# First attention of a four-layer graph network: scores issued two pairs of steps ahead on TensorE, two small operations one step later

### What is the reference?

```python
score = jnp.einsum('ehd,ehd->eh', K[src], Q[dst]) * scale
score = jnp.exp(jnp.clip(score, -5.0, 5.0))[..., None]
msg = V[src] * score
wV = jax.ops.segment_sum(msg, dst, num_segments=N)
Z = jax.ops.segment_sum(score, dst, num_segments=N)
return (wV / (Z + 1e-06)).reshape(N, D)
...
h = x + h_attn
mean = jnp.mean(h, axis=0)
...
return (h - mean) * jax.lax.rsqrt(var + 1e-05) * bn_gamma + bn_beta
```

### Which lines change?

TensorE issues the scores of four steps before the loop instead of two, and in the loop the scores of steps it + 3 and it + 4 instead of it + 1 and it + 2, ahead of the weighted sums of it - 1 and it. ScalarE's store of the spread reciprocals and VectorE's normalising stand after step 9 of the next group instead of after step 8. The banks (two pairs), the 7 buffers, and the places of all other small operations (store of denominators after step 3, columns after 3, invert after 4, widen after 5, spread after 7) stay.

```diff
             pe.wait_ge(qkv0[3]["a"], 34)
-            scores(0)
-            scores(1)
+            for it in range(4):
+                scores(it)
             pe.wait_ge(s_cev, 4)
             degrees(0, False)
             for it, (g, pr, c, i) in enumerate(steps0):
                 if i % 2 == 0:
                     continue
-                for n in (it + 1, it + 2):
+                for n in (it + 3, it + 4):
                     if n < len(steps0):
                         scores(n)
                 weighted(it - 1)
...
                 if g >= 1 and i == 5:
                     widen(g - 1)
-                if g >= 1 and i == 8:
+                if g >= 1 and i == 9:
                     store_spread(g - 1)
...
                 if g >= 1 and i == 4:
                     invert(g - 1)
-                if g >= 1 and i == 8 and g + 1 < len(groups0):
+                if g >= 1 and i == 9 and g + 1 < len(groups0):
                     normalise(g - 1)
```

### What did one profiled run look like?

The page is one execution under the profiler, slowest core; times in us unless marked ns, Lnnn a source line. Parts: engine busy times, 40 slices in busy tenths (PEclk is TensorE's granted clock), DMA queues, the critical chain, the costliest instruction groups (busy, mean ns, idle before and its releaser), DMA issues. The chain is left out here.

```text
span 1422.0 us, 19818 instructions
## 1 busy us (share of the span) xinstructions
PE 1306.8 (92%) x8064; PEld 732.4 (52%) x8064; DVE 851.2 (60%) x1417; ACT 518.2 (36%) x882; POOL 536.5 (38%) x244
## 2 busy tenths in 40 slices
PE   5999979999999679998999999959998999999998
PEld 3656753332323255554444444545445777767775
DVE  6898867878787794003412243371117878888885
ACT  5117863434344340011001211161015656665664
POOL 0000000455555455563455553545204444444443
PEclk9999999999999979999999999979999999999999
DMA  7579999211100311102211113111708687787740
GB/s 209 193 236 328 328 333 323 41 3 2 2 3 2 87 14 2 3 2 89 61 3 2 2 2 105 3 3 2 189 33 203 135 183 170 178 183 175 176 106 23
DMA packets 103925, 147.07 MB, mean 103 GB/s; under 512 B 72985, under 2 KB 73615, under 8 KB 101297
## 3 DMA queue, kind: packets, MB, share of 16 engines
q1 hardware_dynamic: 32911, 144.35, 36.9%
q0 software_dynamic: 70720, 1.06, 5.0%
q10 hardware_dynamic: 195, 0.27, 0.1%
HBM read 86.24 MB, written 59.05 MB: 102 GB/s over the span
## 5 line engine op out<-in xcount | busy, mean ns | idle before, releaser
L654 POOL DMA_INDIRECT edge_weights<-mem x170 | 362.4, 2132 | 616.9 <-DMA edge_weights<-mem 616.7
L400 PE MATMUL ps<-mem 128*128 128x417 f32 (+2 forms) x816 | 319.5, 551 | 7.8 <-ACT mem L1437 2.6
L1562 POOL TENSOR_TENSOR mem<-mem 125x1250 f32<-125x1250 f32 x40 | 148.7, 3718 | 253.0 <-ACT mem L1654 253.0
L400 PEld LDWEIGHTS ps<-mem 128*128 128x128 f32 (+1 forms) x816 | 157.1, 194 | 156.7 <-issue 150.3
L469 PE MATMUL ps<-mem 125*128 125x417 bf16 (+1 forms) x1080 | 206.5, 353 | 7.0 <-ACT mem L206 2.1
L469 PEld LDWEIGHTS ps<-mem 125*128 125x128 bf16 x1080 | 105.8, 98 | 107.7 <-issue 12.8
L1654 ACT ACTIVATE mem<-mem 125x1250 f32<-125x1250 f32 x80 | 108.2, 1353 | 127.9 <-DVE mem L1698 127.8
L1698 DVE CUSTOM_DVE_ANT_0 mem<-ps,mem 125x1251 f32<-125x1251 f32 x80 | 113.6, 1458 | 40.8 <-PE ps L1574 33.6
L999 ACT ACTIVATE mem<-ps 125x834 f32<-125x834 f32 (+1 forms) x120 | 98.4, 862 | 100.5 <-PE ps L894 100.5
L1053 DVE TENSOR_TENSOR mem<-mem 125x834 f32<-125x834 f32 (+1 forms) x120 | 123.3, 1028 | 4.1
L894 PE MATMUL ps<-mem 64*125 64x417 f32 (+1 forms) x480 | 104.2, 546 | 11.4 <-issue 6.8
(11 more groups left out here) (161 smaller groups left out, 1295.8 us busy)
## 6 DMA issues: line engine op xcount, KB each, us to landing
edge_weights<-mem SPq DMA_DIRECT2D x12, 4072.0 KB, 44.2
mem<-edge_weights SPq DMA_DIRECT2D x10, 4375.0 KB
mem<-edge_keys_row SPq DMA_DIRECT2D x10, 1062.5 KB, 5.6
mem<-edge_weights SPq DMA_DIRECT2D x10, 507.8 KB
mem<-in_x SPq DMA_DIRECT2D x10, 448.0 KB
edge_masks<-mem SPq DMA_DIRECT2D x10, 305.2 KB
mem<-edge_masks SPq DMA_DIRECT2D x10, 273.4 KB
edge_weights<-mem POOLq DMA_INDIRECT x170, 3.6
```

What stands on the lines that cost most here:

```text
L400: last = nc.tensor.matmul(bank(u)[:, 0:right.shape[-1]], left, right, start=(j == 0), stop=(j == len(pairs) - 1))
L654: pool.indirect_dma_start(table, bass.IndirectOffsetOnAxis(ap=widx[:, t:t + 1], axis=0), wsum[:, t, :], None, compute_op=ALU.add).then_inc ...
L1562: nc.gpsimd.tensor_tensor(p, p, weights[i % 2][:, :, 2 * pr + 1], ALU.mult).then_inc(s_wp, 1)
```

### How fast was the old version?

| | |
|---|---|
| median of 3 runs | 1431.11 us (1424.3 to 1431.81) |
| profiled execution, its own time | 1423.87 us |
| its span | 1422.0 us |
| PE, DVE, ACT busy over the span | 92%, 60%, 36% |
| scores L894 first to last start | 204.9 to 479.5 us |
| 305 to 330 us (of 25): PE, DVE, ACT busy | 23.51, 20.92, 10.71 us |
| granted PE clock in each 25 us from 230 to 480 us | 1.00 |

### What did the forecast say?

TensorE was taken to bound the first attention. Eleven groups at plus 2.2 us (24 us) and 4 us in group 0 made 28 us on a base of 1424 to 1432 us: 1456 us, range 1443 to 1466.

### What happened to the run time?

Change in run time: +1.0%.

The changed kernel takes 1438.86 us (median of 9 runs, 1438.01 to 1446.45) against 1426.01 us for the kernel before (9 runs, 1419.10 to 1431.81). The ratio is 1.010, with a 95% interval of 1.0078 to 1.0123: 13 us slower. The profiled execution was the slowest of the nine, 1446.45 us.

What follows compares the result with a forecast made beforehand.

Steps and rivals of the forecast that it cites:

- TensorE bounds the attention, and its idle time there is 15.6 us: First attention, 230 to 480 us: TensorE idles 10.9 us for masked weights, 4.7 for exps; earlier scores remove 1.4 a group.
- Two standstills, 2.2 and 1.4 us: Each group: TensorE waits about 2.2 us behind the columns, 1.4 instead of 0.47 behind the spread, for exps queued on ScalarE.
- Group 0 costs 4 us, through three stores of degrees that bar the exps: First attention's group 0: three stores of degrees delay the exps about 0.5 + 0.9 us each, adding 4 us.
- Nothing after the attention takes this back, since TensorE is busy there too: Behind the first attention: TensorE is busy, so the whole 28 us of delay reaches the total.
- The sum for the attention (28 us): First attention: 24 us from eleven groups and 4 us from group 0 lengthen it.
- its 24 us for eleven groups: First attention: each group gains 1.4 us and loses 3.6, plus 2.2 us, eleven times.

Runs made afterwards that it cites:

- the two kernels whose attention ended 23 and 25 us earlier: Changed kernel with small operations two steps later, 1424.07 us; kernel before with only the store of the spread and normalising one step later, 1423.39 us.

### Why the prediction failed on size

**The main cause.** The change makes the first attention 33.5 us longer. Issuing scores two pairs of steps ahead with only two pairs of PSUM banks makes the next scores depend on exps that ScalarE has queued behind its small operations. One is the widening, which waits for VectorE's inversion, which waits for the columns (TensorE's turning of a group's denominators). The other is the store of the spread (TensorE's turning back of the factors). So TensorE stands still 2.1 to 2.6 us behind the columns and 1.36 us behind the spread of every group, where it stood 0.47 us for exps and 0.9 to 1.4 us for masks. With the same lead and those small operations two steps later, the standstills are gone, the groups take 21.05 us instead of 24.8 to 26.8, and the kernel takes 1424.07 us instead of 1438.86. Behind the attention some 13 us come back where TensorE had waited for chains of other engines before, and so the changed kernel is 13 us slower than the kernel before and not 33.

**TensorE bounds the attention, and its idle time there is 15.6 us.** Right for the waits: the 10.9 us ahead of the weighted sums went in the changed kernel. But they did not need the lead: the two small moves alone, scores one pair ahead as before, brought the groups from 23.2 to 21.05 us. That is 21 us over ten groups, so more was to be gained than the waits of 15.6 us showed.

**Two standstills, 2.2 and 1.4 us.** Right in cause and size: 2.1 to 2.6 and 1.36 us. With only the inversion and the widening two steps later the long one vanished and the short one stayed at 1.36 us in all ten groups. The prediction took plus 2.2 us a group eleven times; without the falls of the clock the ten middle groups grew by 1.7 us each. Against the 21.05 us of a group without standstills, what could be gained was 2.1 us a group and not 1.4, and what was lost, in the three groups without a fall, was 3.9 us and not 3.6. The Trainium skill, in "Perfetto Trace Analysis", section "Optimization Strategy", reads the same gap repeated on an engine that should be saturated as possibly too little SBUF or PSUM for the next tile. Here the gap of 1.36 us repeats in all ten groups. No run has more banks; the order of the small operations was enough to end it with the same banks.

**Group 0 costs 4 us, through three stores of degrees that bar the exps.** Right for the stores: three standstills of 1.37 us, 4.1 us. The columns of group 0 come 7.0 us later, as two more things stand in front of them. One more pair of scores goes ahead, 1.67 us, which the last group gives back. And the first scores ran longer at the lower clock: the granted clock was 0.50 from 208 to 210 us, where it was 0.94 in the kernel before, and 16 of these matmuls took 5.93 us where 8 had taken 3.15 and the next 8 1.67.

**A term that was missing: the clock.** The prediction left the clock out. In the profiled execution it fell from 2.4 to 1.2 GHz behind 7 of 11 long standstills, 1.6 us each, 11.2 us. In a second execution it was again 7 of 11, and with only the short standstills of 1.36 us (ten of them) it did not fall from the first columns to the last. The Trainium skill, in "TensorE: Matmul & The Clock Gate", section "A second HAM failure mode: psum-queue depth-cycling", tells of a kernel cycling through PSUM banks whose short idles between groups of matmuls let the clock swing between half and full speed. This trace agrees: granted clock 0.74 in the 6 us with a long standstill, 1.00 in the 6 us before it.

**The step that failed: "Nothing after the attention takes this back, since TensorE is busy there too."** The busy share hid two waits on chains of other engines that the attention hardly moves. VectorE makes the edge masks only after GpSimd's first 90 scatters and its additions. That ended at 667.7 us before and 669.6 us after, while the products of TensorE ahead of it ended 32.8 us later. Before, TensorE waited for this chain, 3.86 us at the longest, with the granted clock at 0.72; after, it did not, the clock was 1.00, and 8.8 us came back. A further 4.3 us came back where the stores of x_saved (the activations kept for the last layer) had held TensorE for 2.60 us with the clock at 0.83. They stand behind the last scatter, which starts only 6.7 us later after the change (997.9 against 991.2 us). Two kernels show this without the change. With matmuls added that make the attention 12 us longer the total grew by 3 us; with 37 us it grew by 21 us, and its trace has 8.8 and 4.3 us back at the same two places. In the other direction, the two kernels whose attention ended 23 and 25 us earlier were no faster (1424.07 and 1423.39 us against 1425.09 and 1424.91), and TensorE waited 32.07 and 25.4 us at the mask chain.

**The total.** Predicted 1456 us, 1443 to 1466; measured 1438.86 us. The direction was right. The sum for the attention (28 us) is near the 33.5 us measured in the trace, but in part by luck: its 24 us for eleven groups are more than the 1.7 us a group that grew without the clock, and the falls of the clock, which it left out, added 11.2. What was missing behind the attention is the 13 us or so that come back. By the profiled executions, 33.5 less 8.8 less 4.3 and less 1.3 in small steps between them makes 19.1 us at the last attention, and 3.5 us are added there: 22.6 us. Of these 3.5, 1.8 us come at one place, where the granted clock is 0.83 from 1190 to 1200 us in the changed kernel and stays at 1.00 in the kernel before; for the rest these traces give no cause. The other eight executions are 6 to 8 us faster than the profiled one. Their mean granted clock is 0.968 to 0.971 against 0.966, which fits fewer falls of the clock but is not shown by a trace.

### What carries over to other kernels?

Before lengthening a producer's lead, walk the queue of the engine between: if a small operation there waits for the producer, everything behind it in that queue is late, and a longer lead moves the needed item behind the wait. Move the small operations by as many steps as the lead, or leave the lead and move only them. And before carrying a stage's gain or loss to the end, look for the first place where the bounding engine waits, even for 3 us, on a chain the stage does not feed. Here that chain took gains of 23 and 25 us whole, and 8.8 us of a loss of 33 us came back at it.

### What was not expected of the hardware?

- TensorE's granted clock fell to half behind idle stretches of only 2.1 to 2.6 us between otherwise full stretches: 14 of 22 such stretches in two executions, and 0 of 30 stretches of 1.36 us in three (these two and the one with inversion and widening later). A fall lasted about 3 us and cost 1.6 us.
- The same program had falls in other groups in a second execution, so one trace gives their number only roughly.
